# The order of SyncE's loads in the second attention step of a two-layer graph kernel

**Trace summary.** The page is one execution under the profiler, slowest core; times in us unless marked ns, Lnnn a source line. Parts: engine busy times, 40 slices in busy tenths (PEclk is TensorE's granted clock), DMA queues, the critical chain, the costliest instruction groups (busy, mean ns, idle before and its releaser), DMA issues.

```text
span 3914.1 us, 66297 instructions
## 1 busy us (share of the span) xinstructions
PE 3599.8 (92%) x25368; PEld 3035.7 (78%) x25368; DVE 3584.0 (92%) x6272; ACT 3066.0 (78%) x3107; POOL 1313.4 (34%) x1467
## 2 busy tenths in 40 slices
PE   8888888888888869999999989999999999999997
PEld 5777777777777757777777768888888788888885
DVE  4999999999999969999999499999999799999998
ACT  6999999999999965555555378888888788888873
POOL 0000000000000000111111155655555468999997
PEclk9999999999999989999999989999999999999998
DMA  3112112112111230000000323333333333333332
GB/s 111 49 56 84 56 56 83 57 56 72 68 56 60 81 118 27 18 21 17 17 17 19 99 83 98 99 102 104 104 104 104 126 110 111 115 115 115 115 119 69
DMA packets 155581, 302.71 MB, mean 77 GB/s; under 512 B 16634, under 2 KB 116986, under 8 KB 151010
## 3 DMA queue, kind: packets, MB, share of 16 engines
q1 hardware_dynamic: 155234, 298.22, 23.7%
HBM read 256.54 MB, written 41.62 MB: 76 GB/s over the span
## 4 chain that ended last, share of the span: by engine, by line
DVE 46%; POOL 23%; ACT 18%; PE 6%; issue 5%; DMA 1%; DVEq 0%; SPq 0%; ACTq 0%; POOLq 0%; PEldq 0%; PEld 0%
DVE b L1379 13%; DVE b L1377 13%; ACT b L1222 5%; ACT b L1223 5%; DVE b L1430 5%; DVE b L1600 3%; DVE b L1375 3%; DVE b L1488 3%; DVE b L1486 2%; POOL b L595 2%; POOL b L592 2%; ACT b L1203 2%; PE ps L973 2%; POOL b L589 2%; POOL b L594 2%
## 5 line engine op out<-in xcount | busy, mean ns | idle before, releaser
L898 PE MATMUL ps<-b 128*128 128x257 f32 x4096 | 911.4, 382 | 22.4 <-DMA b<-in_adjTb 13.4
L973 PE MATMUL ps<-b 128*128 128x257 f32 x4096 | 904.1, 380 | 0.0
L898 PEld LDWEIGHTS ps<-b 128*128 128x128 f32 x4096 | 776.7, 190 | 148.0 <-DMA b<-in_adjTb 14.6
L973 PEld LDWEIGHTS ps<-b 128*128 128x128 f32 x4096 | 772.8, 190 | 113.7 <-ACT b L1160 0.8
L832 PE MATMUL ps<-cb,b 128*128 128x128 f32 x4096 | 507.2, 280 | 198.4 <-ACT b L1050 160.4
L832 PEld LDWEIGHTS ps<-cb,b 128*128 128x128 f32 x4096 | 457.1, 144 | 247.3 <-ACT b L1050 183.3
L1377 DVE SCALAR_TENSOR_TENSOR b<-b 128x4096 f32<-128x4096 f32 x128 | 566.4, 4425 | 13.4 <-ACT b L1044 9.1
L1379 DVE CUSTOM_DVE_ANT_0 b<-b 128x4096 f32<-128x4096 f32 x128 | 566.4, 4425 | 4.4
L558 POOL TENSOR_TENSOR cb<-cb 128x1 f32<-128x1 f32 x32 | 39.5, 1234 | 1391.2 <-DVE cb L1359 1391.2
L1057 ACT ACTIVATE b<-ps 128x1024 f32<-128x1024 f32 x512 | 491.4, 1066 | 8.2 <-PE ps L832 8.2
L1050 ACT ACTIVATE b<-b 128x4096 f32<-128x4096 f32 x128 | 482.2, 3767 | 2.7 <-DVE b L1381 2.2
(11 more groups left out here) (204 smaller groups left out, 4886.0 us busy)
## 6 DMA issues: line engine op xcount, KB each, us to landing
b<-in_adjTb SPq DMA_DIRECT2D x256, 512.0 KB, 3.8
b<-in_adj SPq DMA_DIRECT2D x32, 2048.0 KB, 8.5
h_d<-b SPq DMA_DIRECT2D x63, 128.0 KB, 1.8
b<-h_d SPq DMA_DIRECT2D x63, 128.0 KB, 2.6
b<-in_xT SPq DMA_DIRECT2D x4, 1024.0 KB, 8.5
b<-in_xT SPq DMA_DIRECT2D x32, 128.0 KB, 8.1
gx_d<-b SPq DMA_DIRECT2D x32, 128.0 KB, 1.8
X_d<-b SPq DMA_DIRECT2D x32, 128.0 KB, 8.2
```

The source lines that it names most:

```text
L898: last = mm(b[:, 0:XA], aj[:, q % AJR, e, :], xf[:, j, :], start=(j == 0), stop=(j == NT - 1))
L973: last = mm(o[:, 0:XA], at[:, q % ATR, b, :], xa[:, j, :], start=(j == 0), stop=(j == NT - 1))
```

**Timings so far.**

| | us |
|---|---|
| measured, median of 3 | 3918.88 (3917.27 to 3918.94) |
| the profiled execution | 3915.89, span 3914.1 |
| TensorE matmul busy | 3599.8 (92%) |
| VectorE busy | 3584.0 (92%) |
| ScalarE busy | 3066.0 (78%) |
| GpSimd busy | 1313.4 (34%) |
| the chain that ended last | VectorE 46%, GpSimd 23%, ScalarE 18%, TensorE 6%, issue 5%, DMA 1% |

**Reference program.**

```python
# layer 0: x = layernorm(x + GAT(x, adj)), N = 4096 rows, 256 features, 4 heads
# layer 1 (X = x of layer 0, S = adj):
R = S + eye(N);  R = R / R.sum(-1, keepdims=True)
Z = 0;  Xf = X;  Xa = X
for n in range(2):                       # two steps
    A = top_p_attention(Xa, W1, W2, W3)  # (4096, 4096), softmax with nucleus cut 0.9
    Xf = R @ Xf                          # the hop: second one reads the first one's result
    Xa = A @ Xa
    Z = Z + Xf @ U1[n].T + Xa @ U2[n].T
h = X + Z
out = layernorm(X + layernorm(h) * ln_g + ln_b)
```

**Modification.** SyncE alone is changed. At the start of stage 1 the first four adjacency chunks are issued among the eight reloads of `xa` (one chunk, then two reloads), and the load of `u2` comes behind them. In the middle of the stage, seven of the eight loads of `y_d` over `xf` are issued ahead of the stores of row tiles 30 and 31, and the eighth after these two have landed.

```diff
-            def chunked(dst, src):
-                for q in range(NQ):
+            def chunked(dst, src, lo=0, hi=NQ):
+                for q in range(lo, hi):
                     ld(dst[:, CT * q:CT * (q + 1), 0:256],
                        src[CT * 128 * q:CT * 128 * (q + 1), :].rearrange("(t p) n -> p t n", p=128), s_xl[q])
...
             def reload(q):
-                sp.wait_ge(g["av"], (NT - 1) * NCH + q // 2 + 1)
-                sp.wait_ge(g["acc"], CT * (q + 1))
+                sp.wait_ge(st[0]["av"], (NT - 1) * NCH + q // 2 + 1)
+                sp.wait_ge(st[0]["acc"], CT * (q + 1))
...
             sp.wait_ge(g["gd"], 16 * (NT - NGX))
-            for q in range(NQ):
-                reload(q)
             sp.wait_ge(g["ks"], 16 * NT)
             sp.wait_ge(s_bar, 5 * kS[0])
 
             sp.wait_ge(g["nz"], 16 * NT)
             g = st[1]
-            ld(u2, U2T[1].rearrange("(k p) n -> p k n", p=128), s_l1)
...
+            for c in range(NCH):
+                adjchunk(AJR + c)
+                for q in range(NQ // NCH * c, NQ // NCH * (c + 1)):
+                    reload(q)
             gxload(0)
-            adjpairs(-1, 0)
+            ld(u2, U2T[1].rearrange("(k p) n -> p k n", p=128), s_l1)
             sp.wait_ge(g["xp"], 1)
             qload(1, 2)
             adjpairs(-1, 1)
...
                 if HT in pairs_in(n):
+                    sp.wait_ge(g["ys"], 16 * (NT - 2))
+                    sp.wait_ge(g["R"], NT * NCH)
+                    chunked(xf, y_d, 0, NQ - 1)
                     rstore(n - 1)
                     sp.wait_ge(g["ys"], 16 * NT)
-                    sp.wait_ge(g["R"], NT * NCH)
-                    chunked(xf, y_d)
+                    chunked(xf, y_d, NQ - 1, NQ)
                 adjpairs(n, 0)
```

More of the change, by code:

```diff
@@ L426, in reload @@
             def reload(q):
-                sp.wait_ge(g["av"], (NT - 1) * NCH + q // 2 + 1)
-                sp.wait_ge(g["acc"], CT * (q + 1))
+                sp.wait_ge(st[0]["av"], (NT - 1) * NCH + q // 2 + 1)
+                sp.wait_ge(st[0]["acc"], CT * (q + 1))
                 for i in range(2):
-                    sp.wait_ge(g["xd"][i], 16 * (CT // 2) * (q + 1))
+                    sp.wait_ge(st[0]["xd"][i], 16 * (CT // 2) * (q + 1))
                 ld(xa[:, CT * q:CT * (q + 1), 0:256],
```

**After the run.** About level: a run takes 0.28% less time than it did.

| | before | changed |
|---|---|---|
| median, 10 runs each | 3918.01 us (3914.24 to 3919.35) | 3905.65 us (3902.43 to 3910.37) |
| profiled execution | 3915.89 us, span 3914.1 | 3910.37 us, span 3908.5 |

The ratio is 0.9972, 95% interval 0.9963 to 0.9980: 12.4 us less by the medians, 8 to 14.5 us by the interval. The profiled execution of the changed kernel is its slowest run, so the spans differ by 5.6 us only: its stage 1 already began 5.6 us later (first logits at 2223.82 us against 2218.21), 5 us of it behind a layer 0 that the change doesn't touch (the attention stage ahead of stage 1 began at 1447.0 us against 1441.9). So the stages are compared by distances within one trace.

A forecast was written before the change was run, and what follows sets the result against it. The prediction took the y_d reload, issued behind the first hop's last two stores, to bound the middle of stage 1, with the start worth about 0: 3918.9 - 11.3 = 3907.6 us, predicted as 3907.5, range 3903.5 to 3912.5.

The forecast's parts named there:

- Main cause: Middle of stage 1: the y_d reload behind the last two stores bounds; issuing seven loads earlier gains 10 to 12 us.
- The releaser: Second hop's first row tile: y_d's first load, not the eviction, ends TensorE's 9.08 us idle; start at about 3045.
- the profile's name: Rival, same place: ScalarE's eviction of the attention product (L1246) is the true releaser; time about 3921 us, slower given 0.02.
- The fourth adjacency chunk: Second hop's first row tile: waiting for this chunk adds a microsecond or two to the usual 14.07 us.
- ScalarE as the cap of the gain: Middle of stage 1: ScalarE, free at 3064.13 for the next exponential, caps the gain at about 11.5 us.
- its own end of the row tile: Second hop's first row tile: it ends near 3060 us instead of 3070.7.
- The start of the stage: Start of stage 1: fourth chunk some 5 us sooner, but a later chunk waits behind a GpSimd-dependent store; 0 ± 1 us.

**Why the prediction was right, and where it missed.**

The forecast was 3907.5 us with a range of 3903.5 to 3912.5; measured were 3905.65 (10 runs), against 3918.01 before. By the medians the kernel is 12.4 us faster, with an interval of 8 to 14.5, and the forecast had 11.3.

**Main cause: right, and shown.** The time fell because SyncE no longer holds all eight loads of `y_d` behind the last two stores of the first hop. With seven of the eight loads moved ahead of the stores and nothing else changed, the kernel took 3905.82 us (9 runs) against 3917.09 (18 runs). TensorE lost 9.08 us ahead of the first row tile of the second hop and 2.5 us within it, and VectorE waited 14.19 us for the flags that TensorE gathers behind it. With the loads early that wait is 2.45 us, and the gather comes 11.76 us sooner. The tiles behind it follow at 50.61 us each in both kernels, so nothing is given back.

**The releaser: right against the profile's name.** The profile gave TensorE's 9.08 us to ScalarE's eviction. The forecast read from the tile before, where TensorE began the same work 8.7 us ahead of that eviction, that the first load was the true one. With only that load moved ahead of the stores TensorE did start at once, ahead of the eviction. But the first load was only the first thing that was late: TensorE stopped after 1.90 us, waited 7.35 us for the second load, and the gather came only 1.9 us sooner. The load that ends the wait had only a sixth of the gain in it. The Trainium skill's page "DMA: Bandwidth & Descriptors" ("Anatomy of one DMA — SWDGE (gpsimd) path") says of the DMA engines that they do not wait on semaphores: any such wait happens on the issuing sequencer before dispatch. The trace agrees: before the change no load of `y_d` is issued until 3050.11 us, behind the two stores issued from 3045.77.

**How full the DMA engines were: not in the forecast.** Before, the loads and the next chunks moved 341 GB/s at a DMA share of 1.01 from 3054 to 3067 us, just when TensorE read them. What this cost was small: TensorE waited 0.64 us for the fourth adjacency chunk. Most of the rest of the 2.5 us that the row tile took longer is the clock: behind the 9.08 us of idle time it was granted at 0.50 from 3054 to 3057 us and at 0.84 in the next one, which costs an estimated 1.6 us (half of 2.95 us and 0.16 us). The same page in the Trainium skill ("Specifications") gives about 358 GB/s as the HBM limit of one core. The mean of this stretch lies just under it, but the measurements go past it: the same trace moved 396 GB/s from 3063 to 3066 us, as an adjacency chunk came in with the last loads. Moved ahead, seven loads cost nothing: the stretch of 15 us that holds them moved 296 GB/s with TensorE busy throughout.

**The fourth adjacency chunk: mis-sized.** The forecast allowed a microsecond or two of waiting for it. SyncE issued it 5.7 us after the row tile began (3057.34 against 3051.65), and the row tile took 14.15 us against the usual 14.07, so the wait was 0.1 us. The forecast put the end of the row tile near 3060 us on the time scale of before; it is 3070.64 - 11.76 = 3058.9.

**ScalarE as the cap of the gain: wrong.** The forecast let ScalarE's next exponential limit the gain to about 11.5 us.

```profile
3076.09 3.71 ACT L1203 ACTIVATE b<-b 128x4096 f32<-128x4096 f32 x1 [4.96 <-DVE b L1416]
```

```profile
3071.78 3.71 ACT L1206 ACTIVATE b<-b 128x4096 f32<-128x4096 f32 x1 [0.18 <-ACT b L1255]
```

These are the exponential before and now. It came 11.2 us sooner (3076.09 - 3008.20 = 67.89 us after the gather one tile earlier, then 3071.78 - 3015.05 = 56.73), but TensorE's gather came 11.76 us sooner. From there on TensorE has no idle time, so what counts is when TensorE gets its work. At the start of the stage a run showed it more plainly: with the first two stores issued behind the four chunks that followed them, the exponential came 3.1 us sooner and TensorE's next work 4.8 us, since TensorE waits there for VectorE's mask. The error was small in the middle, as the two distances lie 0.6 us apart there. That the forecast comes so close is in part luck: its 11.3 us lie between the 10.7 that its own end of the row tile gives (3060 against 3070.7) and this cap, and the traces have 11.76, past both.

**The start of the stage: right in size, half right in reason.** The forecast said that the chunk TensorE gets 5 us sooner is worth nothing, because a later chunk stands behind a store that needs GpSimd. With the first four adjacency chunks among the reloads of `xa` and the middle as before, the kernel took 3917.58 us against 3917.09. TensorE did save its wait of 5.27 us, but it lost it ahead of that chunk already: ScalarE was waiting for VectorE's row maximum (14.85 us instead of 7.52) and evicted the third tile's logits no sooner, which cost TensorE 5.36 us. The chunk behind the first stores then held the stage as forecast: with these stores issued behind it VectorE took the first flags 3.1 to 4.9 us sooner than in the five traces without that edit (one run).

**What to carry to other kernels.**

One engine that issues all transfers in one order turns each wait into a wait for everything behind it. Where a reload needs results of which nearly all have long been stored, issue that part ahead of the last stores, and issue enough of it: one load ahead of the rest gave 1.9 us of 11.8. Before moving a load, look past the wait that it ends to the next one on the same engine: the start's 5.27 us came back as 5.36 us a few microseconds later. The worth of a repair in a repeating pipeline is read on the engine that has no idle time in the repetition, here TensorE at 50.61 us a tile.

**What the runs showed of the hardware.**

- TensorE came back slower behind an idle stretch. With the first load alone moved, the granted clock was 0.50 (1.2 GHz) from 3060 to 3064 us, behind 7.35 us of idle time, and 1.00 (2.4 GHz) again from 3066, and 56 matmuls took 14.75 us; usually 64 take 14.07. At the start of the stage the last 16 matmuls behind waits of 6.4 to 9.1 us took 5.67 to 6.79 us, against about 3.5 as a quarter of a row tile, at a mean granted clock of about 0.6. So part of what a stall costs comes behind it.
- In the changed kernel SyncE issued the seven loads of 512 KB in 6.62 us, and they moved at 351 GB/s from 3036 to 3044 us with the DMA engines full (share 1.08). TensorE, reading its operands all the while, was at its usual pace (14.08 us for the attention product's 64 matmuls at 3036.86 us). With adjacency chunks coming in as well it was more for a short stretch: 437 GB/s from 3060 to 3061 us.
